# Queries and keys of an attention block are turned and split while they are projected, and seven PSUM banks are dealt out among logits, denominators and output projections

## The diff under test

In the first stage queries and keys of a tile are turned together on TensorE (five transposes instead of four of the keys alone), split into high and low parts by ScalarE and VectorE, and stored transposed to DRAM in two DMAs per tile, in pieces of 512 bytes. Stacked keys come back from there for each block of four tiles, and the stacked queries of the first two units too. The first stage's loop on the engines is unrolled, and its input has three buffers instead of two. In the second stage a unit's stacked queries are four DMAs from DRAM; the turn and the split of queries are gone. The copy of the denominators moves from VectorE to ScalarE, and the high part of the encoded values from GpSimd to ScalarE. The six logit banks and the side bank become seven banks, dealt out by a list at build time; a half whose two banks do not lie side by side is exponentiated in two instructions. The output projection of a tile is done in two pieces of six matmuls instead of four of three, the denominators come three to four steps earlier, and the ring of probabilities has six places instead of five.

```diff
+                def store(t):
+                    cols = slice(t * P, (t + 1) * P)
+                    sp.wait_ge(rot_split, t + 1)
+                    for part, src in enumerate((rot_hi, rot_lo)):
+                        sp.dma_start(turned_dram[part, :, :, cols].rearrange("n p t -> p n t"),
+                                     src[t % 2][:, :, :].bitcast(F32)).then_inc(rot_stored[t % 2], 16)
+
+                def fetch_k(b):
+                    cols = slice(b * BLOCK, (b + 1) * BLOCK)
+                    for k in range(2):
+                        sp.wait_ge(rot_stored[k], 32 * 2 * (b + 1))
+                    for r in range(4):
+                        src = turned_dram[r % 2, GROUPS - 1].rearrange("(g d) t -> d g t", d=HEAD)
+                        sp.dma_start(k_stack[r * HEAD:(r + 1) * HEAD, :, cols].bitcast(F32),
+                                     src[:, :, cols]).then_inc(k_in[b], 16)
+
+                def fetch_q(g):
+                    for r in range(4):
+                        src = turned_dram[r // 2, g].rearrange("(h d) t -> d h t", d=HEAD)
+                        sp.dma_start(q_stack[g][r * HEAD:(r + 1) * HEAD, :, :].bitcast(F32),
+                                     src[:, :, 0:BLOCK]).then_inc(q_stacked[g], 16)
+
...
+                def rot_high(t):
+                    act.wait_ge(rot_turned, t + 1)
+                    after(act, rot_stored[t % 2], 32 * (t // 2))
+                    act.activation(rot_hi[t % 2][:, :, :], rot_ps[:, 0:QK].rearrange("p (n t) -> p n t", t=P),
+                                   ACT.Copy).then_inc(rot_hi_made, 1)
...
+                def rotate(t):
+                    dve.wait_ge(sin_made, t + 1)
+                    dve.wait_ge(cos_made, t + 1)
+                    after(dve, rot_turned, t - 1)
+                    dve.tensor_tensor(rot[t % 2][:, :], by_cos[t % 2][:, :], by_sin[t % 2][:, :],
+                                      ALU.add).then_inc(rot_made, 1)
...
+                def rot_low(t):
+                    dve.wait_ge(rot_hi_made, t + 1)
+                    after(dve, rot_stored[t % 2], 32 * (t // 2))
+                    dve.tensor_tensor(rot_lo[t % 2][:, :, :], rot_ps[:, 0:QK].rearrange("p (n t) -> p n t", t=P),
+                                      rot_hi[t % 2][:, :, :].bitcast(F32), ALU.subtract).then_inc(rot_split, 1)
...
+                def turn_rot(t):
+                    pe.wait_ge(rot_made, t + 1)
+                    after(pe, rot_split, t)
+                    for n in range(GROUPS):
+                        cols = slice(n * P, (n + 1) * P)
+                        last = pe.transpose(rot_ps[:, cols], rot[t % 2][:, cols], ident[:, :])
+                    last.then_inc(rot_turned, 1)
...
-    RING = 5
+    RING = 6
+    BANKS = 7
     SCALE = float(HEAD) ** -0.5
-    TURN_AT, QHI_AT, QLO_AT, DEN_AT, DEN_SAVE_AT, INVERT_AT = 1, 2, 3, 5, 6, 10
+    DIRECT = 0
+    SUMMED = STEPS - DIRECT
+    ADDS = SUMMED - 1
+    PV_SAVE_AT, DEN_SAVE_AT, INVERT_AT, ENC_HI_AT = (1, 1), (3, 1), 7, (14, 0)
     SPAN = BLOCK // HEAD
     PACKED = 16 * GROUP
-    STACKED = 16 * 4 * GROUP
     LAST = UNITS - 1
...
+    out_at = {(b, j): (KV_HEADS * (b + 1) + 1 + j, 3) for b in range(BLOCKS - 1) for j in range(J)}
+    out_at[BLOCKS - 2, J - 2] = (LAST, 1)
+    out_at[BLOCKS - 2, J - 1] = (LAST, 4)
+    outs = sorted(out_at, key=out_at.get)
...
+        def heads_until(p):
+            return range(max(4 * p + 3, 0) if p else 2, min(4 * p + 7, 2 * TOTAL))
+
+        free = [(n, exp_done, 0) for n in range(BANKS)]
+        logit_banks, den_bank, out_bank = [], {}, {}
+
+        def grant_logits(i):
+            m, *first = free.pop(0)
+            beside = [at for at, bank in enumerate(free[0:3]) if abs(bank[0] - m) == 1]
+            n, *second = free.pop(beside[0] if beside else 0)
+            logit_banks.append((min(m, n), max(m, n), first, second))
+            free.extend([(min(m, n), exp_done, i + 1), (max(m, n), exp_done, i + 1)])
+
+        for i in range(2):
+            grant_logits(i)
+        for p in range(TOTAL // 2):
+            u, pp = divmod(p, PAIRS)
+            for i in heads_until(p):
+                grant_logits(i)
+            for n, bj in enumerate(outs):
+                if out_at[bj] == (u, pp):
+                    out_bank[bj] = free.pop(0)
+            if pp == 0 and u:
+                den_bank[u - 1] = free.pop(0)
+            if pp == 1 and u:
+                free.append((den_bank[u - 1][0], den_saved, u))
+            for n, bj in enumerate(outs):
+                if out_at[bj] == (u, pp - 2):
+                    free.append((out_bank[bj][0], y_made, n + 1))
 
         with nc.Block() as block:
...
-                def fetch(u):
-                    after(sp, q_turned, u)
-                    sp.dma_start(q_raw[:, :, :], q_blk[u // KV_HEADS, u % KV_HEADS]).then_inc(q_fetched, 16)
-
                 def stack(u):
-                    sp.wait_ge(q_split, u + 1)
-                    after(sp, qk_done, 2 * STEPS * (u - 1))
-                    for r, part in enumerate((q_hi, q_hi, q_lo, q_lo)):
-                        for h in range(GROUP):
-                            sp.dma_start(q_stack[u % 2][r * HEAD:(r + 1) * HEAD, h, :].bitcast(F32),
-                                         part[h * HEAD:(h + 1) * HEAD, :].bitcast(F32)).then_inc(q_stacked, 16)
+                    b, g = divmod(u, KV_HEADS)
+                    sp.wait_ge(qk_done, 2 * STEPS * (u - 1))
+                    for r in range(4):
+                        src = turned_dram[r // 2, g].rearrange("(h d) t -> d h t", d=HEAD)
+                        sp.dma_start(q_stack[u % 2][r * HEAD:(r + 1) * HEAD, :, :].bitcast(F32),
+                                     src[:, :, b * BLOCK:(b + 1) * BLOCK]).then_inc(q_stacked[u % 2], 16)
 
                 def invert(u):
...
-                    pool.tensor_copy(enc_hi[b % 2][:, g, :], enc[:, :]).then_inc(enc_hi_made, 1)
...
-                def high_q(u):
-                    act.wait_ge(q_turned, u + 1)
-                    after(act, q_stacked, STACKED * u)
-                    act.activation(q_hi[:, :], side[:, :], ACT.Copy).then_inc(qhi_made, 1)
-
-                high_q(0)
+                def save_den(u):
+                    act.wait_ge(den_done, u + 1)
+                    after(act, den_packed, PACKED * u)
+                    act.activation(den_sb[:, :], lg[:, den_bank[u][0], :], ACT.Copy).then_inc(den_saved, 1)
+
+                def high_enc(u):
+                    b, g = divmod(u, KV_HEADS)
+                    act.wait_ge(enc_made, u + 1)
+                    after(act, out_done, J * (b - 1))
+                    act.activation(enc_hi[b % 2][:, g, :], enc[:, :], ACT.Copy).then_inc(enc_hi_made, 1)
...
+                        low, high = logit_banks[i][0:2]
+                        if high == low + 1:
+                            act.activation(wide, lg[:, low:high + 1, :].rearrange("p h t -> p (h t)"),
+                                           ACT.Exp, scale=SCALE).then_inc(exp_done, 1)
+                        else:
+                            act.activation(wide[:, 0:BLOCK], lg[:, low, :], ACT.Exp, scale=SCALE)
+                            act.activation(wide[:, BLOCK:], lg[:, high, :], ACT.Exp,
+                                           scale=SCALE).then_inc(exp_done, 1)
+                        if (s, half) == PV_SAVE_AT and u:
                             save_pv(u - 1)
-                    if s == QHI_AT and u < LAST:
-                        high_q(u + 1)
+                        if (s, half) == DEN_SAVE_AT and u:
+                            save_den(u - 1)
+                        if (s, half) == ENC_HI_AT and u:
+                            high_enc(u - 1)
...
-                def low_q(u):
-                    dve.wait_ge(qhi_made, u + 1)
-                    after(dve, q_stacked, STACKED * u)
-                    dve.tensor_tensor(q_lo[:, :], side[:, :], q_hi[:, :].bitcast(F32),
-                                      ALU.subtract).then_inc(q_split, 1)
-
-                def save_den(u):
-                    dve.wait_ge(den_done, u + 1)
-                    after(dve, den_packed, PACKED * u)
-                    dve.tensor_copy(den_sb[:, :], side[:, :]).then_inc(den_saved, 1)
...
-                def turn_q(u):
-                    pe.wait_ge(q_fetched, 16 * (u + 1))
-                    after(pe, den_saved, u - 2)
-                    after(pe, y_made, sum(at < (u - 1, 0) for at in out_at.values()))
-                    for j in range(J):
-                        last = pe.transpose(side[:, j * P:(j + 1) * P], q_raw[:, j, :], ident[:, :])
-                    last.then_inc(q_turned, 1)
...
+                    low, high, first, second = logit_banks[i]
+                    after(pe, *first)
+                    after(pe, *second)
...
+                for i in range(2):
+                    logits(i)
+                for p in range(TOTAL // 2):
+                    u, pp = divmod(p, PAIRS)
```

(245 more changed lines are left out.)

234 lines of the change are left out of this document (81 added, 153 removed).

## The computation

```python
x = x + attention(layernorm(x)); x = x + ffn(layernorm(x)); x = x + ssm(layernorm(x)); x = x + ffn(layernorm(x))

def attention(x):
    q = rms_norm(x @ q_kernel)          # 2048 x 512, norm over all heads at once
    k = rms_norm(x @ k_kernel)          # 2048 x 128
    v = x @ v_kernel
    q, k = q * cos + rotate_half(q) * sin, k * cos + rotate_half(k) * sin
    logits = einsum('btkgh,bskh->bkgts', q * H ** -0.5, k)
    probs = softmax(logits)
    return einsum('bkgts,bskh->btkgh', probs, v) @ out_kernel
```

## The kernel as it stood

| quantity | before |
| --- | --- |
| time, median of 3 runs | 1965.22 us (1964.66 to 1966.23) |
| time of the profiled execution | 1963.99 us |
| its span in the profile | 1962.2 us |
| PE (TensorE matmul) busy over the span | 1768.2 us (90%) |
| DVE (VectorE) busy | 1363.6 us (69%) |
| ACT (ScalarE) busy | 992.2 us (51%) |
| POOL (GpSimd) busy | 576.0 us (29%) |

### One profiled run, no edit

The page is one execution under the profiler, slowest core; times in us unless marked ns, Lnnn a source line. Parts: engine busy times, 40 slices in busy tenths (PEclk is TensorE's granted clock), DMA queues, the critical chain, the costliest instruction groups (busy, mean ns, idle before and its releaser), DMA issues. The chain is left out here.

```text
span 1962.2 us, 25317 instructions
## 1 busy us (share of the span) xinstructions
PE 1768.2 (90%) x8828; PEld 1165.0 (59%) x8828; DVE 1363.6 (69%) x1712; ACT 992.2 (51%) x1335; POOL 576.0 (29%) x387
## 2 busy tenths in 40 slices
PE   6959998999999998799999578888989989799998
PEld 5733333444344434587888456666766766688886
DVE  6849999999999986444433487778687787343443
ACT  4548887888888874332222364353443543342221
POOL 5630221112111210341101246507327246351110
PEclk9979999999999999899999878998998989899999
DMA  3232111212121210521011320010100100431110
GB/s 114 81 120 52 39 33 40 54 39 80 54 54 42 76 28 28 167 80 65 17 48 65 103 86 12 23 32 11 33 22 22 43 0 22 134 102 65 64 43 22
DMA packets 67460, 108.62 MB, mean 55 GB/s; under 512 B 13984, under 2 KB 22304, under 8 KB 67232
## 3 DMA queue, kind: packets, MB, share of 16 engines
q1 hardware_dynamic: 67360, 107.37, 17.5%
HBM read 69.34 MB, written 21.09 MB: 46 GB/s over the span
## 5 line engine op out<-in xcount | busy, mean ns | idle before, releaser
L579 ACT ACTIVATE at_probs<-at_slot 128x1024 f32<-128x1024 f32 x512 | 504.1, 1027 | 141.0 <-PE at_slot L694 136.0
L605 DVE TENSOR_TENSOR at_sums<-at_sums,at_probs 128x2048 f32<-128x2048 f32 x224 | 531.3, 2372 | 38.6 <-ACT at_probs L579 23.3
L694 PE MATMUL at_slot<-at_q_stack,k_stack 128*128 128x512 f32 x1024 | 327.6, 429 | 13.1 <-DMA at_q_stack<-at_q_lo 13.1
L694 PEld LDWEIGHTS at_slot<-at_q_stack,k_stack 128*128 128x128 f32 x1024 | 173.0, 191 | 264.9 <-ACT at_probs L579 175.2
L1080 PE MATMUL f_gu_ps<-f_u_hi,f_gu_hi 128*128 128x512 f32 x704 | 281.6, 400 | 9.8 <-issue 7.2
L1080 PE MATMUL f_gu_ps<-f_u_lo,f_gu_hi 128*128 128x512 f32 x704 | 281.0, 399 | 0.0
L705 PE MATMUL at_pv<-at_probs,v_all 128*32 128x512 f32 x2048 | 276.9, 613 | 0.0
L1008 DVE SCALAR_TENSOR_TENSOR f_h<-f_gu_ps,f_scale,f_act_g 128x512 f32<-128x512 f32 x88 | 66.0, 750 | 215.1 <-ACT f_act_g L949 215.0
L543 POOL TENSOR_TENSOR at_enc<-at_pv_sb,at_inverse 128x512 f32<-128x512 f32 x15 | 32.8, 2186 | 526.2 <-DMA at_inverse<-den_inverse 526.2
L949 ACT ACTIVATE f_act_g<-f_gu_ps,f_scale 128x512 f32<-128x512 f32 x88 | 60.6, 688 | 237.9 <-PE f_gu_ps L1080 237.8
L1080 PEld LDWEIGHTS f_gu_ps<-f_u_hi,f_gu_hi 128*128 128x128 f32 x704 | 134.2, 191 | 43.5 <-issue 9.2
(11 more groups left out here) (238 smaller groups left out, 3088.5 us busy)
## 6 DMA issues: line engine op xcount, KB each, us to landing
f_stage<-w_ffn SPq DMA_DIRECT2D x22, 512.0 KB, 3.7
at_q_stack<-at_q_hi SPq DMA_DIRECT2D x128, 64.0 KB, 2.0
at_q_stack<-at_q_lo SPq DMA_DIRECT2D x128, 64.0 KB, 2.0
f_stage<-w_ffn SPq DMA_DIRECT2D x22, 256.0 KB, 4.0
qkv_x<-x SPq DMA_DIRECT2D x16, 256.0 KB, 2.7
q_rotated<-qkv_q_rot SPq DMA_DIRECT2D x16, 256.0 KB, 2.0
at_q_raw<-q_rotated SPq DMA_DIRECT2D x16, 256.0 KB, 3.1
at_y<-x SPq DMA_DIRECT2D x4, 1024.0 KB, 5.7
```

Of the source, the lines that this page charges most:

```text
L579: act.activation(wide, slots[(2 * k + half) % 3][:, :, :].rearrange("p h t -> p (h t)"), ACT.Exp, scale=SCALE).then_inc(exp_done, 1)
L605: dve.tensor_tensor(acc[:, :], first, probs[:, k % RING, :], ALU.add).then_inc(added, 1)
L694: last = pe.matmul(slots[i % 3][:, h, :], k_stack[:, u % KV_HEADS, s * P:(s + 1) * P], q_stack[u % 2][:, 2 * half + h, :], start=True, sto ...
```

## Forecast, written ahead of the run

In the attention units VectorE and TensorE were taken to share the limit. Savings of 7 (turning) + 14 (waits) + 14 (transition) + 3 (projection) = 38 us gave 1927 us, 8 times in 10 between 1904 and 1950; faster 0.91.

## Timing with the edit

The kernel now needs 1.0% more time.

| quantity | before | after |
| --- | --- | --- |
| median time | 1964.94 us (1962.16 to 1966.23) | 1984.83 us (1984.06 to 1985.85) |
| ratio, 95% interval | | 1.0103 (1.0086 to 1.0121) |
| span of the profiled execution | 1962.2 us | 1983.5 us |
| first logit matmul of the units | 131.7 us | 171.5 us |
| from there to the last reciprocal of denominators | 654.6 us | 634.6 us |

What follows compares the result with a forecast made beforehand.

Steps and rivals of the forecast that it cites:

- In the projection stage a few small VectorE operations go and a wider one comes: 3 us less.: Projection stage: VectorE loses a few small operations and gains a wider one, for 3 us less.
- The way to a slower kernel that the prediction named: Projection stage: 32 transposed stores, 125 us unless overlapped, pace it at twice that, unit gains lost; about 2005 us; slower: 0.06.
- The transition between the stages: Between the stages, 110 to 150 us: with stacks already loaded, 14 of TensorE's 19 idle us go.
- The units: Attention units: 7 us from query turning leaving TensorE plus 14 us of its idle time.
- the turning of queries that leaves TensorE: Attention units: the step holding it lasts 2.57 us instead of 2.12; 0.45 us in each of 15 units, 7 us.
- waits of TensorE for VectorE: Attention units: VectorE falls behind TensorE in load, so these waits mostly go; 14 of about 24 us idle taken.

## Review

### Why the prediction was wrong

**The main cause: loads that stand behind late stores in one in-order DMA queue.** In the projection stage of the changed kernel VectorE waits 57.1 us for input tiles; in the kernel before it waited 6.5 us. From the seventh tile on every load is issued after the store of an older tile, and that store waits for a split that VectorE does near the end of its step, so a step cannot begin until stores and load have been issued and the load has landed: 8.1 to 8.7 us for an ordinary tile, where the kernel before took 5.5 to 5.9 us. Twelve gathers of queries and keys issued in one go between a store and a load made one wait of 18.8 us, and four gathers another of 8.4 us. With the loads issued one place earlier, all else the same, the kernel took 1953.5 us; with the gathers also spread over the tiles it took 1937.8 us, 47.1 us less than the changed kernel and 27.2 us less than the kernel before, with the same DMAs and bytes. In both runs the units took as long as in the changed kernel, to within 0.5 us.

The Trainium skill, "DMA: Bandwidth & Descriptors", section "Queues, rings and completion order", says that each DMA engine takes descriptors of a ring in the order in which they stand there. The trace agrees: the load issued behind the twelve gathers landed 10.9 us after its issue, where 4.0 us was the median landing.

**The step that failed: "In the projection stage a few small VectorE operations go and a wider one comes: 3 us less."** It counted the operations of an engine that was busy 53 of 60 us (40 to 100 us of the kernel before), and not what starts each of its steps. The stage got 51.1 us longer (its last work ended at 165.4 us instead of 114.3). The new stores and gathers were seen in the diff, but judged by how long they take to land, not by what they hold up in the queue's order of issue. The loads' wait for them, 50.6 us more for VectorE, stood nowhere in the sum.

**The way to a slower kernel that the prediction named had the right stage and the wrong mechanism.** It priced the 32 transposed stores at 3.9 us each, 125 us in all, and had them pace the stage by their traffic, for 2005 us. That time does not follow from its own terms: 125 us is 11 us over the stage's 114, and twice 125 us would be 136 us over it. The stores landed in 2.6 and 3.5 us in the median. With loads ahead and gathers spread, the DMA engines were busier than in the changed kernel (0.80 against 0.54 from 40 to 100 us) and TensorE was busy 56 of 60 us instead of 32. Traffic still showed in places: two loads of that run came 1.6 and 1.9 us late, and at the end of the changed kernel's projection ScalarE waited 6.5 us for a store to land that was issued behind four gathers. The other way round, the kernel before with only its query store moved to a place ahead of the next load, and released later in the step, took 1977.8 us, 12.8 us more without any new traffic.

**The transition between the stages: 14 us expected, 11.3 us measured.** In the kernel before, TensorE ran 1.1 of the 17.4 us from the last work of the projection to the first logits, while the first unit's queries were fetched, turned, split and stacked; the prediction had their stacks loaded beforehand. The stretch is now 6.1 us long. Bringing the stacks of the first units in early worked as argued.

**The units: 21 us expected, 20.0 us measured, but in other places.** The prediction took 7 us for the turning of queries that leaves TensorE and 14 us for waits of TensorE for VectorE, mostly in the early units. Many of those waits did go: TensorE's waits ahead of the denominators were 21.9 us in the kernel before and 4.3 us in the changed kernel; from the waits of the kernel before:

```profile
PE at_side L715 <- DVE at_q_lo L610: 13.8, 5, 3.0
PE at_side L715 <- DVE at_sums L605: 8.1, 9, 2.1
```

Measured from one of ScalarE's copies of a unit's values to the next, units 1 to 4 gave 2.8 us, units 5 to 13 gave 3.6 us, and the last two units gave 13.4 us. Two things were missed. In the last unit of the kernel before, denominators and projections shared one bank, and TensorE waited twice for VectorE to read it, 8.1 us in all; in the changed kernel no such wait stands in the last two units. In these rows of the timeline before, the second wait ends as VectorE's read of the bank does, and value matmuls that took 1.94 us instead of 1.06 follow (the granted clock was 0.91 from 760 to 780 us). No run tested the bank alone:

```profile
746.88 0.50 PE L726 MATMUL at_side<-at_wo_hi,at_enc_hi 128*128 128x512 f32 x1 [4.05 <-DVE at_den_sb L616]
...
763.26 0.68 DVE L626 TENSOR_TENSOR at_y<-at_y,at_side 128x512 f32<-128x512 f32 x1
...
764.04 0.47 PE L726 MATMUL at_side<-at_wo_hi,at_enc_hi 128*128 128x512 f32 x1 [4.08 <-issue]
...
765.78 1.94 PE L705 MATMUL at_pv<-at_probs,v_all 128*32 128x512 f32 x8
```

And the change brought a new wait: ScalarE copies a unit's values half a step later than before, and TensorE waits for it 1.2 us in each of 15 units, 17.9 us in all, more than the 7 us expected of the turning. With that copy alone moved back to its old place the kernel took 1976.3 us, 8.6 us less, and the units 7.2 us less, not 17.9: part of the time went back into waits for VectorE's sums, which were 10.2 us instead of 4.3. So the units' sum was right in part by luck: the 8.1 us of waits that went in the last unit lay outside the stretches from which the 14 us were read, the 7.2 us that the copy cost stood in no term, and the two nearly cancel. How much of the rest came from the turning alone was not measured.

**The sum.** 39.8 us lost ahead of the units, 20.0 us won in them, 19.9 us slower by the medians. With the loads ahead of the stores and the gathers spread, 1937.8 us was measured, 11 us above the predicted 1927.

### What to carry to other kernels

When a diff adds a store to a queue that also carries loads, write down for each load what stands ahead of it in that queue and when the last of that is released: in these runs the load started no earlier, however idle the DMA engines were. Issue loads as soon as their buffer is free, ahead of stores that wait for late work, and spread bulk transfers between them. A third input buffer gained nothing here while the queue's order kept it empty: the changed kernel had three and waited, the kernel before had two and did not.

### What the runs showed of the hardware

Three things stand in the traces. A busier set of DMA engines did little harm as long as the loads were early (3.5 us of waits in two later tiles): 201 GB/s at a DMA share of 0.80 with TensorE at 56 of 60 us, against 130 GB/s at 0.54 with TensorE at 32. Issuing took time on the queue's own engine: four gathers of keys 2.58 us, eight of queries 6.30 us, and the load behind all twelve 1.33 us instead of 0.65. And TensorE's granted clock fell while it waited: in the changed kernel's transition it ran nothing and the granted clock was 0.50 of full speed, the 1.2 GHz level; from 40 to 100 us, where VectorE, whose results it needs, waited up to 18.8 us for input, it was 0.80, where the run with early loads and spread gathers had 1.00, the 2.4 GHz level. What the lower clock cost was not measured.
